# Scores between the last maximum units of a prologue, and three jobs of the last head group one step earlier or later

### Which function is being tuned?

```python
def reference(x, Wq, bq, Wk, bk, Wv, bv, Wo, bo, w_gate, w_up, w_down):
    # x: 4 x 1024 x 128, f32; 16 query heads of 8, 4 key/value heads; hidden width 384
    xn = _layernorm(x)
    ...
    q, k = q * cos + rotate_half(q) * sin, k * cos + rotate_half(k) * sin
    k, v = repeat(k, 4), repeat(v, 4)
    scores = einsum('bthd,bshd->btsh', q, k) / sqrt(8)
    context = einsum('btsh,bshd->bthd', softmax(scores, over s), v)
    attention = context @ Wo.T + bo
    gate, up = xn @ (w_gate / 127).T, xn @ (w_up / 127).T
    return x + attention + (silu(gate) * up) @ (w_down / 127).T
```

### Which lines change?

It acts in two places. In the prologue: the layer norm statistics of the second and third batch entries are each divided between ScalarE (first half) and VectorE (second half); the third bf16 part of the first half's rotated rows is computed by VectorE and not by GpSimd; the filler matmuls before the second half's replication are taken out; two of the three first feed-forward matmul pairs stand in the replication in their place, and the third behind unit 6; the projections stand behind other units and in another order and other banks; and the first four scores stand behind units 44 to 47, where they stood behind all units. In the last group: the transpose of the maxima is in step 4 (it was in 5), that of the first context half in step 9 (8), that of the output stage in step 10 (9).

```diff
-PE_XN, PE_FFN, PE_S1, PE_V = (2, 4, 10, 12, 14, 16), (5, 7, 9), (18, 20, 22, 24), (26, 28)
-PE_VT, PE_Q = (33, 35), (30, 32, 37, 39, 41, 43)
-
-IDLE_X, IDLE_PARTS = 20, (3, 3, 0, 4, 2, 4)
-NEG_BEHIND = HU + 4
+
+
+
+PE_XN, PE_FFN, PE_Q1, PE_V = (2, 4, 12, 14, 16, 18), 6, (8, 10), (20, 22)
+PE_S1, PE_VT, PE_Q = (24, 26, 28, 30), (32, 34), (36, 38, 40, 42)
+
+IDLE_X, IDLE_PARTS = 20, (3, 3, 0)
+NEG_BEHIND = HU + 5
...
-FOR_NEXT = ((GATE, 0), (UP, 0), (GATE, 1), (UP, 1), (GATE, 2), (UP, 2), (NEG_T, 0))
+JOB_LAST = {1: (DOWN, 0), 2: (DOWN, 1), 4: (NEG_T, 1), 9: (CTX, 0)}
...
-OUT_AT[NG - 1] = output_steps(OUTS - 2)
+OUT_AT[NG - 1] = {10: (STAGE, OUTS - 2), 12: (PROJ, 2 * OUTS - 4), 14: (PROJ, 2 * OUTS - 3)}
...
-    jobs = [JOB_AT[s]] if s in JOB_AT and (g < NG - 1 or JOB_AT[s] not in FOR_NEXT) else []
+    job_at = JOB_AT if g < NG - 1 else JOB_LAST
+    jobs = [job_at[s]] if s in job_at else []
...
-        xnt_banks = (banks[:, 0, :], acc_ps[:, :])
+        def xnt_bank(b, h):
+
+            return banks[:, 2 + h, :] if b == 1 else (banks[:, 0, :], acc_ps[:, :])[h]
...
         def first_ffn_bank(c):
-            return banks[:, (2, 3, 1)[c], :]
+            return (banks[:, 0, :], acc_ps[:, :], banks[:, 1, :])[c]
...
+        X_DMAS = (16, 32, 16, 16)
+        SUMS = 2 * HT + 2
         TWIN_DMAS = 16 * len(TWINS)
+
+        RAW_Q, RAW_LAST = {1: 1, 2: 4, 3: 5}, (2, 3)
         block = ctx.enter_context(nc.Block())
...
-            pool.wait_ge(part_res, 1)
-            pool.wait_ge(part_mid, 1)
-            nc.gpsimd.tensor_tensor(part[:, 0, 2, HALF[0]], res[:, HALF[0]], part[:, 0, 1, HALF[0]],
-                                    ALU.subtract).then_inc(part_lo[0], 1)
             pool.wait_ge(rstd_done, 2)
             normalise(pool, nc.gpsimd, 1, xn_done_pool)
...
-                nc.scalar.activation(raw[i][:, k, :], s_ps[:, n, :, :].rearrange("p a c -> p (a c)"), ACT.Identity,
+                made = RAW_Q[i] if i else RAW_LAST[n]
+                act.wait_ge(q_ps, made)
+                nc.scalar.activation(raw[i][:, k, :], s_ps[:, i % 2 if i else 1 - n, :, :].rearrange("p a c -> p (a c)"), ACT.Identity,
                                      bias=bias_sb[:, col:col + 1]).then_inc(raw_done, 1)
 
...
-            def root_later(tiles, made, n):
-                act.wait_ge(made, n)
-                nc.scalar.activation(sd[:, tiles], ve[:, tiles], ACT.Sqrt).then_inc(sd_done, 1)
+            def root_later(tiles, n, i):
+                act.wait_ge(eps_done, i)
+                root(tiles, n)
 
             def sum_tiles(b):
 
-                act.wait_ge(x_in[b], 32)
-                for t in range(NT):
+                k, n = (b - 1) * HT, (b - 1) * SUMS
+                act.wait_ge(x_in[b], X_DMAS[b])
+                for t in range(HT):
                     nc.scalar.activation(xn[:, b, t, :], y_all[:, b * NT + t, :], ACT.Identity,
-                                         accum_out=sums[:, 0, t:t + 1]).then_inc(sum_done, 1)
-                act.wait_ge(sum_done, NT)
-                nc.scalar.activation(centre[:, :], sums[:, 0, :], ACT.Copy, scale=-1.0 / D).then_inc(sum_done, 1)
-                nc.scalar.activation(mv[:, b * NT:(b + 1) * NT, 0], sums[:, 0, :], ACT.Copy,
+                                         accum_out=sums[:, 0, k + t:k + t + 1]).then_inc(sum_done, 1)
+                act.wait_ge(sum_done, n + HT)
+                nc.scalar.activation(centre[:, k:k + HT], sums[:, 0, k:k + HT], ACT.Copy,
+                                     scale=-1.0 / D).then_inc(sum_done, 1)
+                nc.scalar.activation(mv[:, b * NT:b * NT + HT, 0], sums[:, 0, k:k + HT], ACT.Copy,
                                      scale=1.0 / D).then_inc(sum_done, 1)
 
-            def sum_squares(b):
-
-                act.wait_ge(sum_done, NT + 2)
-                for t in range(NT):
+            def sum_squares(b, tiles):
+
+                k = (b - 1) * HT
+                act.wait_ge(sum_done, (b - 1) * SUMS + HT + 2)
+                for t in tiles:
                     nc.scalar.activation(xn[:, b, t, :], y_all[:, b * NT + t, :], ACT.Square,
-                                         bias=centre[:, t:t + 1], accum_out=sums[:, 1, t:t + 1]).then_inc(sum_done, 1)
+                                         bias=centre[:, k + t:k + t + 1],
+                                         accum_out=sums[:, 1, k + t:k + t + 1]).then_inc(sum_done, 1)
 
             root(slice(0, NT), 2 * NT + 1)
             sum_tiles(1)
+            sum_squares(1, range(HT))
             copy_xn_T(0)
-            sum_squares(1)
+            root_later(slice(NT, 2 * NT), 3 * NT + 2, 1)
+            sum_tiles(2)
             split_high(0)
+            sum_squares(2, range(HT // 2))
             split_mid(0)
-            root_later(slice(NT, 2 * NT), eps_done, 1)
+            sum_squares(2, range(HT // 2, HT))
+            split_high(1)
             copy_rows(0, ka[0][:, HALF[0]])
-            split_high(1)
             copy_rows(1, qa[0][:, 0, HALF[0]])
             split_mid(1)
             copy_rows(2, qa[0][:, 1, HALF[0]])
             copy_rows(3, ka[0][:, HALF[1]])
             for i in range(PAIRS):
                 copy_rows(4 + i, qa[0][:, i, HALF[1]])
-            root(slice(2 * NT, NTT), 6 * NT + 2)
+            root_later(slice(2 * NT, NTT), 6 * NT + 3, 2)
...
+            act.wait_ge(const_in, 32)
+            copy_later(1, 0)
             for b in range(2, B):
                 copy_xn_T(b)
-            act.wait_ge(const_in, 32)
-            for n in range(2):
-                copy_later(0, n)
             act.wait_ge(vt_ps, 1)
             nc.scalar.activation(v_T[:, :], s_ps[:, 0, :, :], ACT.Identity,
                                  bias=bias_sb[:, B_V:B_V + 1]).then_inc(vt_done, 1)
-            copy_later(1, 1)
+            for n in range(2):
+                copy_later(0, n)
             act.wait_ge(v_ps, 1)
-            nc.scalar.activation(v_all[:, :, :, :], s_ps[:, 0, :, :], ACT.Copy).then_inc(v_done, 1)
+            nc.scalar.activation(v_all[:, :, :, :], s_ps[:, 1, :, :], ACT.Copy).then_inc(v_done, 1)
             copy_neg(0, 0, first_bank(NEG_BEHIND + 1))
-            copy_later(2, 1)
+            copy_later(2, 0)
             copy_later(3, 0)
...
-            token_stats(0)
-            aggregate(0, 0)
+            token_stats(range(NT))
+            aggregate(range(NT), NT)
             add_eps(slice(0, NT), 2 * NT)
             root(slice(0, NT), 0)
             dve.wait_ge(rstd_done, 1)
             normalise(dve, nc.vector, 0, xn_done, halves=2)
-            token_stats(2)
-            aggregate(2, 2 * NT + 1)
+            token_stats(range(NT + HT, 2 * NT))
+            aggregate(range(NT + HT, 2 * NT), 2 * NT + 1 + HT)
+            add_eps_sums(1)
+            add_eps(slice(NT + HT, 2 * NT), 3 * NT + 1)
...
+            def low(h):
+                dve.wait_ge(part_res, h + 1)
+                dve.wait_ge(part_mid, h + 1)
+                nc.vector.tensor_tensor(part[:, 0, 2, HALF[h]], res[:, HALF[h]], part[:, 0, 1, HALF[h]],
+                                        ALU.subtract).then_inc(part_lo, 1)
 
             rotate(0, 0)
             rotate(0, 1)
             rotate(1, 0)
             rest_of_high(0)
             rotate(1, 1)
-            dve.wait_ge(sum_done, 2 * NT + 2)
-            nc.vector.tensor_scalar(ve[:, NT:2 * NT], sums[:, 1, :], 1.0 / D, EPS, ALU.mult, ALU.add)\
-                .then_inc(eps_done, 1)
+            low(0)
             rope_half(1)
             root(slice(NT, 2 * NT), 1)
             rest_of_high(1)
-            token_stats(3)
-            dve.wait_ge(part_res, 2)
-            dve.wait_ge(part_mid, 2)
-            nc.vector.tensor_tensor(part[:, 0, 2, HALF[1]], res[:, HALF[1]], part[:, 0, 1, HALF[1]],
-                                    ALU.subtract).then_inc(part_lo[1], 1)
-            aggregate(3, 4 * NT + 1)
-            add_eps(slice(2 * NT, NTT), 6 * NT + 1)
+            token_stats(range(2 * NT + HT, 3 * NT))
+            low(1)
+            aggregate(range(2 * NT + HT, 3 * NT), 3 * NT + 2 + HT)
+            token_stats(range(3 * NT, NTT))
+            aggregate(range(3 * NT, NTT), 5 * NT + 2)
+            add_eps_sums(2)
+            add_eps(slice(2 * NT + HT, NTT), 6 * NT + 2)
...
+                if b == 1:
+                    pe.wait_ge(select_done, 2 * (1 + PAIRS))
+                if b == 2:
+                    pe.wait_ge(gu_done, 3 * (h + 1))
...
+            def first_ffn(c):
+                for n in range(2):
+                    ffn_in(0, n, c, first_ffn_bank(c)[:, n * CH:(n + 1) * CH])
+
             pe.wait_ge(xnt_done, 2)
             pe.wait_ge(select_in, 16)
             for h in range(2):
                 if h == 1:
                     pe.wait_ge(rope_mul, 2 * NH)
                 for n in range(PARTS):
-                    keep_busy(IDLE_PARTS[PARTS * h + n])
+                    if h == 0:
+                        keep_busy(IDLE_PARTS[n])
```

(131 more changed lines are left out.)

### What does the profiler show before the change?

The page is one execution under the profiler, slowest core; times in us unless marked ns, Lnnn a source line. Parts: engine busy times, 40 slices in busy tenths (PEclk is TensorE's granted clock), DMA queues, the critical chain, the costliest instruction groups (busy, mean ns, idle before and its releaser), DMA issues.

```text
span 755.8 us, 13786 instructions
## 1 busy us (share of the span) xinstructions
PE 722.8 (96%) x4933; PEld 218.8 (29%) x4934; DVE 683.1 (90%) x1262; ACT 624.0 (83%) x1303; POOL 228.7 (30%) x373
## 2 busy tenths in 40 slices
PE   6899999999999999999999999999999999999987
PEld 5532222232222222232322222232322222232322
DVE  5898999999999999999999999999999999999931
ACT  4536988888898988889888888889888888989886
POOL 3676762235412762112021211211121221202100
PEclk9999999999999999999999999999999999999999
DMA  9334331011311112011111101011110101110020
GB/s 297 102 130 115 109 115 43 1 40 26 116 33 34 33 65 84 2 32 33 33 33 33 33 2 45 21 33 34 33 33 27 39 2 33 33 33 2 2 85 29
DMA packets 30723, 38.26 MB, mean 51 GB/s; under 512 B 5600, under 2 KB 20448, under 8 KB 30400
## 3 DMA queue, kind: packets, MB, share of 16 engines
q1 hardware_dynamic: 27680, 30.18, 14.0%
q0 software_dynamic: 1440, 4.72, 1.7%
q10 hardware_dynamic: 1536, 2.49, 1.0%
HBM read 23.28 MB, written 11.53 MB: 46 GB/s over the span
## 4 chain that ended last, share of the span: by engine, by line
PE 75%; DVE 14%; ACT 6%; DMA 2%; issue 2%; SPq 0%; POOL 0%; ACTq 0%; DVEq 0%; POOLq 0%
PE acc_ps L1184 29%; PE banks L1080 20%; DVE mx L925 13%; PE banks L1100 10%; PE banks L1104 7%; ACT probs L719 5%; PE banks L1191 4%; PE banks L1199 3%; DMA y_all<-in_x 2%; PE banks L1162 1%; PE banks L1040 1%; PE banks L1234 1%; PE banks L1207 1%; PE banks L1061 0%; DVE row_max L931 0%
## 5 line engine op out<-in xcount | busy, mean ns | idle before, releaser
L925 DVE TENSOR_REDUCE mx<-banks 128x1 f32<-128x512 f32 x1024 | 638.4, 682 | 30.0 <-PE banks L1080 26.7
L719 ACT ACTIVATE probs<-banks 128x512 f32<-128x512 f32 x1024 | 549.2, 606 | 93.3 <-PE banks L1100 88.1
L1100 PE MATMUL banks<-qc,kc 51*128 51x512 bf16 x1024 | 304.9, 383 | 11.2 <-ACT probs L719 6.1
L1080 PE MATMUL banks<-ka,qa 48*128 48x512 bf16 x1024 | 301.8, 382 | 7.4 <-DVE mx L925 7.4
L1184 PE MATMUL acc_ps<-probs,v_grp 128*32 128x512 f32 x2048 | 273.4, 606 | 1.2 <-ACT probs L719 1.0
L1080 PEld LDWEIGHTS banks<-ka,qa 48*128 48x128 bf16 x1024 | 67.1, 94 | 291.3 <-DVE mx L925 246.2
L578 POOL TENSOR_TENSOR neg_max<-row_max,nought 128x16 bf16<-128x16 f32 x32 | 7.1, 222 | 316.8 <-DVE row_max L931 309.5
L1100 PEld LDWEIGHTS banks<-qc,kc 51*128 51x128 bf16 x1024 | 64.3, 94 | 45.7 <-ACT probs L719 42.5
L1104 PE MATMUL banks<-xn_T,w_ffn 128*128 128x256 f32 x192 | 66.3, 429 | 0.0
L1184 PEld LDWEIGHTS acc_ps<-probs,v_grp 128*32 128x32 f32 x2048 | 40.3, 108 | 85.7 <-ACT probs L719 58.8
L602 POOL TENSOR_TENSOR gated<-gu 128x256 f32<-128x256 f32 x48 | 35.3, 735 | 73.7 <-ACT gu L801 73.7
(11 more groups left out here) (108 smaller groups left out, 354.5 us busy)
## 6 DMA issues: line engine op xcount, KB each, us to landing
qa<-q_rows SPq DMA_DIRECT2D x28, 192.0 KB, 3.4
qc<-q_rows SPq DMA_DIRECT2D x56, 96.0 KB, 2.7
q_rows<-part POOLq DMA_DIRECT2D x18, 256.0 KB, 4.1
ka<-k_later SPq DMA_DIRECT2D x24, 96.0 KB, 2.1
kc<-k_later SPq DMA_DIRECT2D x24, 96.0 KB, 2.2
out<-y_all SPq DMA_DIRECT2D x16, 128.0 KB, 2.0
y_all<-in_x SPq DMA_DIRECT2D x3, 512.0 KB, 11.9
k_rows<-part SPq DMA_DIRECT2D x6, 256.0 KB, 3.0
```

The lines of the kernel that those rows point to most:

```text
L719: nc.scalar.activation(probs[:, s % SLOTS, j, :], banks[:, score_bank(g, G * s + j), :], ACT.Exp, scale=SCALE).then_inc(exp_done, 1)
L925: nc.vector.tensor_reduce(out=mx[:, h, col, k:k + 1], in_=ps, op=ALU.max, axis=AX.X).then_inc(max_done, 1)
L1080: nc.tensor.matmul(ps, qa[par][rows, j // 2, t * P:(t + 1) * P], ka[par][rows, k * W:(k + 1) * W], start=True, stop=True).then_inc(a_ready, 1)
L1100: nc.tensor.matmul(banks[:, score_bank(g, u), :], kc[par][rows, kt * P:(kt + 1) * P], qc[par][rows, h, j // 2, :], start=True, stop=True). ...
```

### How fast was the old version?

| quantity | value |
|---|---|
| time, median of 3 | 758.31 us (757.91 to 759.13) |
| profiled execution, its own time | 758.32 us |
| its span | 755.8 us |
| TensorE busy | 722.8 us, 96% |
| VectorE busy | 683.1 us, 90% |
| ScalarE busy | 624.0 us, 83% |
| chain that ended last | TensorE 75%, VectorE 14%, ScalarE 6% |
| mean granted clock of TensorE | 0.995 |

### What happened to the run time?

New time over old: 0.9953, so close to no change.

The changed kernel takes 755.08 us (median of six, 752.54 to 755.31), the kernel before 758.0 us (median of six, 757.81 to 759.13). The ratio is 0.9953, with a 95% interval of 0.9941 to 0.9966: faster by 0.3% to 0.6%, 2.9 us. The profiled execution took 754.67 us and has a span of 752.5 us.

A forecast was written before the change was run, and what follows sets the result against it. TensorE sets the pace in the unchanged steady groups, so only waits in the prologue and last group could move the time: 1.6 + 0.6 + 0.8 = 3.0 us, 758.3 - 3.0 = 755.3 us, range 752.9 to 757.6.

The forecast's parts named there:

- the third bf16 part leaves the chain: Before the units: 0.9 us leave the chain as GpSimd's operation goes to VectorE; counted as 0.6 us gained after offsets.
- the gap closes and the clock should hold: Handover from units to steps: scores between the last units let ScalarE start its exponentials sooner; 1.6 us gained.
- the transpose of the maxima a step earlier: Last group: maxima come some 2 us earlier, so ScalarE's 0.87 us idle wait for scores goes; 0.8 us gained.
- The slower way: Before the last units: late maxima stall TensorE, VectorE starves, clock falls; about 760 us; chance of slower by over 0.2%: 0.06.

### Why was the prediction right in its sum, and where its steps were not?

The forecast was 755.3 us, 3.0 us faster, and 755.08 us was measured, 2.9 us faster. The sum held by luck: of its three terms one held in size but not in its reason, and two were wrong by 1.9 and 1.8 us, which cancelled.

The main cause of the measured gain is that VectorE reaches the first maximum unit 2.5 us sooner, since it no longer stands for 2.02 us for the load of the third batch entry, and has 1.24 us of statistics instead of 2.28 ahead of the rotation of the queries and keys. With only that wait put back, the first unit came 1.4 us later in the trace; the kernel took 756.24 us, on another chip than the changed kernel's 755.08. The second cause, worth 1.8 us, is the handover from the units to the steps. The place of the first scores between the last units is 1.1 us of it: with them behind all units that stretch took 21.9 us for 20.8, and the kernel 757.2 us. The other 0.7 us belong to the rest of the prologue and were not tried apart. The last group took 1.0 us of the gain back.

- *Ahead of the units: the third bf16 part leaves the chain, 0.6 us.* This step failed. The gain there was 2.5 us, and none of it is shown to be the third part's: with that operation on GpSimd again the kernel took 754.62 us beside 755.11 unaltered on the same chip. The whole of TensorE's shorter chain can hardly have given more than the 0.52 us for which the first reduction stood for TensorE in the kernel before; in the changed kernel TensorE starts the first unit's matmul at 23.92 us, 1.8 us ahead of VectorE. The chain of waits of the kernel before named the load (12 us of DMA, then VectorE's statistics at 13.82 us); the forecast costed the operation that the diff moved, and not the wait that the divided statistics take away.
- *At the handover the gap closes and the clock should hold, 1.6 us.* The size agrees, the clock did not hold. From the 32nd unit to the 61st the changed kernel gained 1.8 us, and yet its granted clock is 0.50 and 0.70 from 60 to 64 us. In two executions with the scores in the same place, where it did hold, this stretch took 19.4 us for 20.8, another 1.4 us gained. With the clock held, as the step had it, the gain would have been 3.2 us and not 1.6, so the size is right by luck.
- *In the last group the transpose of the maxima a step earlier comes some 2 us earlier and saves the wait for its DMA, 0.8 us.* This step failed, with the wrong sign. The wait for the DMA did go. But the transpose was put one step earlier in TensorE's program, while its input comes from the last maximum unit, by way of VectorE and GpSimd, and it already ran 1.7 us behind that unit. A step earlier it runs 1.6 us behind it, with TensorE standing for 1.65 us, then 4 us of clock at 0.50 and 0.65, and ScalarE without scores. The stretch from the last unit's reduction to the end grew from 32.8 to 33.8 us. With this transpose alone back in its old step it is 32.2 us and the kernel takes 753.19 us; with the context and the output back as well it is 32.8 us, as in the kernel before. So the context and the output one step later are worth 0.6 us, and the transpose one step earlier costs 1.7 us.
- *The slower way, maxima of the first half too late for the scores behind unit 44.* It did not happen: 4.2 us of lead stand at the first weighted sums (60.05 us for 64.20 in the two chains), and no wait for that DMA shows among the waits of the prologue.

One thing the forecast did not look at varies from execution to execution: when the second batch entry's load lands. Where it had landed when ScalarE came to that entry's statistics, at 8.3 to 8.6 us, the changed kernel's first unit is at 25.7 to 25.8 us; where ScalarE waited for it until 9.3 to 9.5 us, the first unit is at 26.1 to 26.2, as these statistics stand ahead of the copy on which the projections wait.

### What carries over to other kernels?

Before an in-order engine's job is moved ahead, look at how long after its last input it runs now: where that is already the latency of the path between them, moving it only makes the engine stand, with everything behind it. Take a stretch's chain of waits before costing what a diff moves: the largest gain here was a wait for a load that no moved operation named. And a right total does not confirm the terms: a common mark in the traces (here the first and the last of 1024 like operations) cuts the span into parts that can be held against each term.

### What did the runs show of the hardware?

The time of one kernel goes with the granted clock of the execution. Executions of the kernel with the third part on GpSimd took 750.49 us at a mean clock of 0.999 and 755.08 us at 0.993, with nothing changed between them; the changed kernel took 752.54 us at 0.997 and 754.67 to 755.31 us at 0.992 to 0.993. The rows of two traces show one such place, worth 1.4 us: from 60 to 64 us the clock is 0.50 and 0.70 in the changed kernel and 1.00 in the execution with the last group's three jobs put back, and in both TensorE was busy for 3.54 of the 4 us ahead of it. The clock of 0.50 is 1.2 GHz of 2.4. The Trainium skill, page "TensorE: Matmul & The Clock Gate", Part 1, names just these two levels for a kernel on one core, and the windows with 0.50 and 1.00 agree. Where the rest of the 4.6 us between the first pair lies was not traced. So a difference of 1 us between two such kernels has to be read from parts of the trace with the same clock.

With the third part on GpSimd an operation of 8 columns took 0.89 us on VectorE, where its neighbours took 0.17 us, and ended as GpSimd's subtraction of 512 columns did (19.08 + 1.59 = 20.67 us, and 19.80 + 0.89 = 20.69 us); the kernel before shows the same 0.89 us at 21.16 us beside GpSimd's 1.59 us from 20.44. The Trainium skill, page "SBUF — State Buffer", section "SBUF: two separate sides", says that the two engines share a port pair which one of them holds for a whole instruction, against a VectorE operation with two inputs in SBUF; both traces agree.
